# State-space stage of a four-layer model on one core: step size and weighted input moved from VectorE to ScalarE and GpSimd

## The chip, the cores and the metric

The kernel runs on one core of one Trainium2 chip. The metric is the device time of one launch in microseconds (us), taken as the median of several runs. TensorE is written PE, VectorE DVE, ScalarE ACT, GpSimd POOL and SyncE SP, as the profile writes them.

## The reference

The model has four layers on 2048 tokens of width 128 (4 sequences of 512): attention, a mixture of eight experts, a selective state-space layer, and a second mixture of experts. Each adds its input and ends in a layer norm. The change lies in the third layer, whose core is this:

```
x_act   = silu(causal_conv(x_in))
x_db    = einsum('ble,er->blr', x_act, W_x)
dt_lr, Bm, Cm = x_db[..., :64], x_db[..., 64:80], x_db[..., 80:]
delta   = softplus(einsum('blr,re->ble', dt_lr, W_dt) + b_dt)
A       = -exp(A_log)
...
dA = exp(d_t[..., None] * A)
h  = dA * h + (d_t * u_t)[..., None] * B_t[:, None, :]
y  = einsum('ben,bn->be', h, C_t)
...
y = (y + u * D) * silu(z);  out = y @ W_out
```

There are 256 inner channels and 16 states per channel. `delta` is the step size; `d_t * u_t`, the step size times the activated input, is here called the weighted input.

## The kernel before, in words

The inner channels lie on the 128 partitions in two halves, so one sequence (a "batch" `b`, 0 to 3) is a tile of 128 x 1024: two halves of 512 time steps. For each batch the kernel walks over the 16 states `j`; `n = 16 b + j` numbers all 64 of them. One state takes four engines, each with its own stream of instructions, held together by semaphores:

- ACT, `decay` (L926): `dA` = exp(A times the step size), two instructions of 512 columns, into one of two buffers. It may start when the scan two states back has ended (`st_set`).
- DVE, `state` (L1326, L1333): `dbu` = weighted input times the spread row of B (into PSUM), and then the scan over time, which writes the state into one of two buffers `st`.
- POOL, `states` (L1454): `hc` = state times the spread row of C, into one of four buffers.
- PE, `add_up` (L690): adds `hc` to the running sum over states in PSUM.

SP loads the spread rows of B and C, four slots deep; a slot is loaded again when POOL has finished with it (L400).

Within the 16 states of batch `b` the rest of the layer for batch `b + 1` is woven in at fixed states: `turn_xn`, `convolve`, `project_z`, `project_low` (at j = 10), `project_dt` (at j = 11) on PE; `activate`, `activate_z`, `take_low` (j = 10), `soft_parts` (j = 11), `soft_log` (j = 12) on ACT. So is the tail of batch `b - 1`: `gate_sum` (j = 1), `project_out`, `add_residual`, `apply_norm`, `turn_normed` (j = 8), `route_out` (j = 9). The order is written out by hand in the functions `states` of the engines; each engine works strictly in that order.

The step size of the next batch is softplus(p) = max(p, 0) + log(1 + exp(-|p|)), with p in two PSUM banks (`LOOSE`, banks 0 and 3). `soft_parts` forms |p|, the exponential, 1 + it and what was lost in that sum; `soft_log` takes the logarithm; POOL's `lost_part` (L1442, L1444, after its state 13) joins the logarithm and the lost part. Then at the batch's end, after the scan of state 15, DVE runs `hand_over` (L1300: max(p, 0) plus that) and `weigh_input` (L1305: step size times `xa`, into PSUM as `du`). Only then does it begin state 0 of the next batch.

## Time and profile before

| what | us |
|---|---|
| median of 3 runs (781.17 to 784.58) | 783.93 |
| the profiled execution, its own time | 779.94 |
| its span in the profile | 778.2 |
| DVE busy in the span | 427.5 (55%) |
| PE busy | 585.1 (75%) |
| ACT busy | 328.1 (42%) |
| POOL busy | 353.5 (45%) |

The numbers of instructions and their times below come from that one profiled execution; times are counted from its span's start. The state-space states run from about 287 to 546 us of it. A stretch in which an engine is busy nearly all the time bounds the stage; idle time of the other engines costs nothing there. A row of the timeline gives the start, the duration, the engine, the line, the operation, and in brackets how long the engine had been idle before and who released it.

### The profile page before, as it was taken

The page shows a single profiled execution, that of the slowest core. Times are in us where ns is not written, and L with a number is a line of the kernel's source. Part 1 is how long each engine was busy: PE and PEld are TensorE (multiplying, and loading weights), DVE is VectorE, ACT ScalarE, POOL GpSimd, SP SyncE. Part 2 cuts the span into 40 slices and gives each one's busy share as a digit, 9 for nine tenths or more (in the row PEclk, how much of TensorE's full clock was granted, in tenths as well). Part 3 has the DMA queues.
Part 4 walks back from the last instruction along what each step waited for, and adds up shares of the span by engine and source line. Part 5 has one row for each costly group of instructions (what it writes and reads, how often), then busy time and mean ns, then how long its engine had stood idle before and what let it go on. Part 6 is the DMA issues. An engine that isn't in the chain of part 4 may idle for free.

```text
span 778.2 us, 9134 instructions
## 1 busy us (share of the span) xinstructions
PE 585.1 (75%) x2522; PEld 345.9 (44%) x2523; DVE 427.5 (55%) x725; ACT 328.1 (42%) x578; POOL 353.5 (45%) x279
## 2 busy tenths in 40 slices
PE   6886897878785738849777895575588899999930
PEld 4754575555553313314323341231344666666620
DVE  2345561000012669999999999998257333332336
ACT  3433334434443365763874674342122244434410
POOL 1001225566652306685677666566100356555423
PEclk9998799999998669999997987989799999999975
DMA  3513001111113933433443343342000111111131
GB/s 108 170 36 123 14 13 36 38 39 40 37 33 89 390 113 136 135 125 136 137 151 117 127 164 108 108 157 73 14 1 1 24 35 41 35 36 34 33 112 55
DMA packets 35133, 65.58 MB, mean 84 GB/s; under 512 B 6111, under 2 KB 23207, under 8 KB 34464
## 3 DMA queue, kind: packets, MB, share of 16 engines
q1 hardware_dynamic: 29824, 51.19, 19.6%
q0 software_dynamic: 4992, 9.32, 4.6%
q10 hardware_dynamic: 288, 4.72, 1.6%
q8 instruction: 14, 0.23, 0.1%
q14 instruction: 15, 0.12, 0.0%
HBM read 57.60 MB, written 8.52 MB: 85 GB/s over the span
## 4 chain that ended last, share of the span: by engine, by line
PE 43%; issue 15%; DVE 15%; POOL 11%; ACT 8%; another core or an unknown queue 4%; DMA 2%; POOLq 1%; SPq 0%; DVEq 0%; ACTq 0%
PE ps L597 8%; PE ps L578 8%; DVE wide L1333 7%; POOL wide L1454 5%; PE ps L580 4%; POOL w L1454 4%; PE ps L532 4%; PE ps L589 4%; ACT work L926 3%; PE ps L690 2%; PE ps L518 2%; PE ps L522 2%; PE ps L523 2%; PE ps L632 1%
## 5 line engine op out<-in xcount | busy, mean ns | idle before, releaser
L1333 DVE TENSOR_TENSOR_SCAN wide<-work,ps 128x1024 f32<-128x1024 f32 x64 | 146.2, 2284 | 3.6 <-ACT work L926 1.8
L926 ACT ACTIVATE work<-work,a_neg 128x512 f32<-128x512 f32 (+1 forms) x128 | 84.5, 712 | 105.6 <-DVE wide L1333 85.3
L1477 POOL DMA_INDIRECT xin<-xn_rows,source x78 | 76.1, 975 | 110.2 <-DVE dest L1150 76.6
L1483 POOL DMA_INDIRECT y_choice<-yout,dest x78 | 78.9, 1012 | 86.6 <-ACT yout L753 62.7
L1454 POOL TENSOR_TENSOR wide<-wide,w 128x1024 f32<-128x1024 f32 x32 | 75.5, 2361 | 70.0 <-DVE wide L1333 70.0
L690 PE MATMUL ps<-w,ident 128*128 128x512 f32 x128 | 70.6, 685 | 28.5 <-POOL w L1454 28.5
L1454 POOL TENSOR_TENSOR w<-wide,w 128x1024 f32<-128x1024 f32 x32 | 77.4, 2422 | 32.1 <-DVE wide L1333 32.1
L1175 DVE COPY xT<-ps 128x128 f32<-128x128 f32 x78 | 22.7, 291 | 120.3 <-PE ps L572 68.5
L690 PE MATMUL ps<-wide,ident 128*128 128x512 f32 x128 | 65.7, 637 | 26.2 <-POOL wide L1454 26.2
L1326 DVE TENSOR_TENSOR ps<-ps,w 128x1024 f32<-128x1024 f32 x64 | 78.9, 1233 | 7.1 <-DVE wide L1333 0.9
L1180 DVE TENSOR_TENSOR wide<-wide,ps 128x512 f32<-128x512 f32 x39 | 26.8, 688 | 75.3 <-ACT wide L818 56.6
L597 PE MATMUL ps<-w,wide 128*128 x312 | 44.4, 287 | 18.9 <-ACT yout L753 17.0
L589 PEld LDWEIGHTS ps<-ident,wide 128*128 128x128 f32 x312 | 38.9, 142 | 42.1 <-issue 40.6
L690 PEld LDWEIGHTS ps<-w,ident 128*128 128x128 f32 x128 | 25.8, 215 | 67.2 <-POOL w L1454 44.3
L753 ACT ACTIVATE wide<-ps 128x512 f32<-128x512 f32 x78 | 46.4, 595 | 19.4 <-remote 10.2
L690 PEld LDWEIGHTS ps<-wide,ident 128*128 128x128 f32 x128 | 23.3, 193 | 62.4 <-POOL wide L1454 40.7
L818 ACT ACTIVATE wide<-ps 128x512 f32<-128x512 f32 x39 | 23.3, 597 | 65.2 <-PE ps L580 53.7
L597 PEld LDWEIGHTS ps<-w,wide 128*128 128x128 f32 x312 | 39.1, 197 | 23.5 <-issue 23.5
L589 PE MATMUL ps<-ident,wide 128*128 128x128 f32 x312 | 47.5, 275 | 0.1
L578 PE MATMUL ps<-w,xT 128*128 x78 | 42.6, 629 | 3.3 <-DVE xT L1175 2.0
L597 PE MATMUL ps<-wd,wide 128*128 x312 | 41.8, 277 | 2.4 <-ACT yout L753 2.2
L578 PE MATMUL ps<-wg,xT 128*128 x78 | 41.2, 610 | 1.4 <-DVE xT L1175 1.1
(231 smaller groups left out, 928.4 us busy)
## 6 DMA issues: line engine op xcount, KB each, us to landing
w<-bc_rows SPq DMA_DIRECT2D x64, 512.0 KB, 3.6
w<-in_w ACTq DMA_DIRECT2D x2, 2304.0 KB, 9.0
w<-y_choice SPq DMA_DIRECT2D x16, 256.0 KB, 3.6
wg<-in_wg SPq DMA_DIRECT2D x1, 2304.0 KB, 10.4
wu<-in_wu SPq DMA_DIRECT2D x1, 2304.0 KB, 15.4
wd<-in_wd SPq DMA_DIRECT2D x1, 2304.0 KB, 20.4
xin<-xn_rows,source POOLq DMA_INDIRECT x78
y_choice<-yout,dest POOLq DMA_INDIRECT x78
```

The lines of the kernel that those rows point to most:

```text
L532: last = mm_(ps[:, 2 + b % 2, q * P:(q + 1) * P], sT[b % 2][:, j, q * P:(q + 1) * P], wc[:, NE * HID + j * D:NE * HID + (j + 1) * D], star ...
L578: last = mm_(bank(hbank[0] + p), xT[p][:, :], wa[:, ds(e, HID)], start=True, stop=True)
L589: last = tr(ps[:, 2 + p, j * P:(j + 1) * P], hs[p][:, j * P:(j + 1) * P], ident[:, :])
L597: last = mm_(bank(1, D), hT[p][:, j * P:(j + 1) * P], wc[:, ds(e + j * D, D)], start=(j == 0), stop=(j == HB - 1))
L690: last = mm_(bank(6 + h), ident[:, :], hc[j % 4][:, h, :], start=False, stop=(j == NS - 1))
L753: return A(dst, src, ACT.Copy, **kw)
L926: last = A(dA[j % 2][:, h, lo:S], delta[:, h, lo:S], ACT.Exp, scale=a_neg[:, j + h * NS:j + h * NS + 1])
L1326: V.tensor_tensor(dbu, du, bc_all[j % 4][:, 0:S].unsqueeze(1).to_broadcast([P, EH, S]), ALU.mult)\
L1333: V.tensor_tensor_scan(st[j % 2].rearrange("p h t -> p (h t)"), dA[j % 2].rearrange("p h t -> p (h t)"), dbu.rearrange("p h t -> p (h t)") ...
L1454: G.tensor_tensor(hc[j % 4], st[j % 2], bc_all[j % 4][:, S:2 * S].unsqueeze(1).to_broadcast([P, EH, S]), ALU.mult).then_inc(hc_set, 1)
L1477: G.indirect_dma_start(out=xin[i % 4][:, :], out_offset=None, in_=xn_rows, in_offset=bass.IndirectOffsetOnAxis(ap=source[:, i:i + 1], axis ...
L1483: G.indirect_dma_start(out=y_choice, out_offset=bass.IndirectOffsetOnAxis(ap=dest[:, y:y + 1], axis=0), in_=yout[y % 4][:, :], in_offset=N ...
```

## The change

For batches 1 to 3 DVE no longer forms the step size and the weighted input. ACT writes max(p, 0) into `delta` (two `Relu` instructions inside `soft_parts`). POOL does four steps of `step_size`, one behind each of its states 11, 12, 13 and 14: lost part, its sum with the logarithm, `delta += ` that, and `u1 = delta * xa`. ACT copies `u1` into `du` (`take_du`) after the first decay of the new batch, and DVE's state 0 waits for that copy. There are two `delta` buffers and three `st` buffers. `project_low`, `project_dt`, `take_low`, `soft_parts` and `soft_log` move two states earlier, `turn_normed` and `route_out` four states later. Batch 0 keeps its old path.

```diff
-        delta = area(7176, EH, S)
+        delta = [area(7176, EH, S), area(10248, EH, S)]
...
+        st.append(halves_in(w1, 3 * EH * S))
...
             def turn_xn(x):
                 pe.wait_ge(xn_set, x + 1)
-                if x > 0:
-                    pe.wait_ge(delta_set, x)
+                if x == 1:
+                    pe.wait_ge(delta_set, 1)
+                if x >= 2:
+                    pe.wait_ge(relu_set, x - 1)
+                if x >= 3:
+                    pe.wait_ge(*nT_set[1].at(x - 2))
...
-                    if after and j == 8:
+                    if before and j == 8:
+                        project_low(b + 1)
+                    if before and j == 9:
+                        project_dt(b + 1)
+                    if after and j == 12:
                         turn_normed(b - 1)
-                    if after and j == 9:
+                    if after and j == 13:
                         route_out(b - 1)
-                    if before and j == 10:
-                        project_low(b + 1)
-                    if before and j == 11:
-                        project_dt(b + 1)
...
                 else:
+                    for h in range(EH):
+                        last = A(delta[x % 2][:, h, :], bank(LOOSE[h]), ACT.Relu)
+                    last.then_inc(relu_set, 1)
                     steps.link(A(u1, u2, ACT.Identity, bias=1.0))
...
+            def take_du(x):
+                act.wait_ge(step_set, x)
+                act.wait_ge(dbu_set, x * NS)
+                cp(du, u1).then_inc(du_set, 1)
...
                 decay(b * NS, 0)
+                if after:
+                    take_du(b)
...
-                    if after and j == 8:
+                    if before and j == 8:
+                        take_low(b + 1)
+                    if before and j == 9:
+                        soft_parts(b + 1)
+                    if before and j == 10:
+                        soft_log(b + 1)
+                    if after and j == 13:
                         router(1, b - 1, LOOSE[0])
...
+                if n >= NS and j == 0:
+                    dve.wait_ge(du_set, n // NS)
...
-                if n >= 2:
-                    dve.wait_ge(hc_set, n - 1)
-                V.tensor_tensor_scan(st[j % 2].rearrange("p h t -> p (h t)"),
+                if n >= 3:
+                    dve.wait_ge(hc_set, n - 2)
+                V.tensor_tensor_scan(st[n % 3].rearrange("p h t -> p (h t)"),
...
-                if before:
-                    hand_over(b + 1)
-                    weigh_input(b + 1)
...
-            def lost_part(x):
+            def step_size(x):
 
                 pool.wait_ge(soft_one, x + 1)
                 link(G.tensor_tensor(u2, u2, u3, ALU.subtract))
+                yield
                 pool.wait_ge(soft_ln, x + 1)
-                G.tensor_tensor(u2, u2, u1, ALU.add).then_inc(soft_fix, 1)
+                link(G.tensor_tensor(u2, u2, u1, ALU.add))
+                yield
+                pool.wait_ge(relu_set, x)
+                G.tensor_tensor(delta[x % 2], delta[x % 2], u2, ALU.add).then_inc(delta_set, 1)
+                yield
+                pool.wait_ge(delta_set, x + 1)
+                G.tensor_tensor(u1, delta[x % 2], xa, ALU.mult).then_inc(step_set, 1)
+                yield
...
-                    if j == 13 and b < NB - 1:
-                        lost_part(b + 1)
+                    if 11 <= j < 15 and b < NB - 1:
+                        next(size)
```

How the streams stand at three places. The line numbers of the changed kernel are a little higher than those of the kernel before.

POOL, the end of batch 0, from state 11 on, before. Rows that write `wide` or `w1` from a state and `w2` are the `hc` products; those on `work` are the steps of the step size; the number behind `bc_loaded` is the state modulo 4.

```order
L1454 TENSOR_TENSOR w1<-wide,w2 128x1024 [waits bc_loaded3,y_sum,st_set]
L1454 TENSOR_TENSOR wide<-wide,w2 128x1024 [waits bc_loaded0,y_sum,st_set]
L1454 TENSOR_TENSOR wide<-wide,w2 128x1024 [waits bc_loaded1,y_sum,st_set]
L1442 TENSOR_TENSOR work<-work 128x1024 [waits soft_one]
L1444 TENSOR_TENSOR work<-work 128x1024 [waits soft_ln,pool_step]
L1454 TENSOR_TENSOR w1<-wide,w2 128x1024 [waits bc_loaded2,y_sum,st_set]
L1454 TENSOR_TENSOR w1<-wide,w2 128x1024 [waits bc_loaded3,y_sum,st_set]
```

The same stretch of POOL in the changed kernel:

```order
L1471 TENSOR_TENSOR w1<-w1,w2 128x1024 [waits bc_loaded3,y_sum,st_set]
L1450 TENSOR_TENSOR work<-work 128x1024 [waits soft_one]
L1471 TENSOR_TENSOR wide<-wide,w2 128x1024 [waits y_sum,bc_loaded0,st_set,pool_step]
L1453 TENSOR_TENSOR work<-work 128x1024 [waits soft_ln]
L1471 TENSOR_TENSOR wide<-wide,w2 128x1024 [waits y_sum,bc_loaded1,st_set,pool_step]
L1456 TENSOR_TENSOR work<-work 128x1024 [waits relu_set]
L1471 TENSOR_TENSOR w1<-w1,w2 128x1024 [waits bc_loaded2,y_sum,st_set]
L1459 TENSOR_TENSOR work<-work 128x1024 [waits delta_set]
L1471 TENSOR_TENSOR w1<-wide,w2 128x1024 [waits bc_loaded3,y_sum,st_set]
```

Two steps have become four, and they stand singly behind the products of states 11 to 14 instead of together behind state 13.

DVE, from the last scan of batch 0 to the first of batch 1 (the scan is printed as SCALAR_TENSOR_TENSOR with `dA_set` among its waits), before:

```order
L1326 TENSOR_TENSOR ps<-ps,w2 128x1024 [waits st_set,bc_loaded3]
L1333 SCALAR_TENSOR_TENSOR wide<-work,ps 128x1024 [waits hc_set,dA_set,dbu_set]
L1300 SCALAR_TENSOR_TENSOR work<-ps,work 128x1024 [waits dA_set,soft_fix]
L1305 TENSOR_TENSOR ps<-work 128x1024 [waits delta_set]
L1326 TENSOR_TENSOR ps<-ps,w2 128x1024 [waits st_set,bc_loaded0,dve_step]
```

In the changed kernel:

```order
L1338 TENSOR_TENSOR ps<-ps,w2 128x1024 [waits st_set,bc_loaded2]
L1345 SCALAR_TENSOR_TENSOR w1<-work,ps 128x1024 [waits hc_set,dA_set,dbu_set]
L1338 TENSOR_TENSOR ps<-ps,w2 128x1024 [waits st_set,bc_loaded3]
L1345 SCALAR_TENSOR_TENSOR wide<-work,ps 128x1024 [waits hc_set,dA_set,dbu_set]
L1338 TENSOR_TENSOR ps<-ps,w2 128x1024 [waits du_set,st_set,bc_loaded0]
```

L1300 and L1305 are gone from DVE, and the first product of the batch waits for `du_set`, the copy by ACT.

ACT, the stretch from the decay ahead of `soft_parts` to the next decay but one, before (decay of state 12 first, batch 0):

```order
L926 ACTIVATE work<-work,a_neg 128x512 [waits st_set]
L926 ACTIVATE work<-work,a_neg 128x511
L901 ACTIVATE work<-ps 128x512 [waits delta_set,dl_ps]
L901 ACTIVATE work<-ps 128x512
L903 ACTIVATE work<-work 128x1024 [waits act_step]
L907 ACTIVATE work<-work 128x1024 [waits act_step]
L908 ACTIVATE work<-work 128x1024 [waits act_step]
```

In the changed kernel (decay of state 10 first):

```order
L940 ACTIVATE work<-work,a_neg 128x512 [waits st_set]
L940 ACTIVATE work<-work,a_neg 128x511
L907 ACTIVATE work<-ps 128x512 [waits delta_set,dl_ps]
L907 ACTIVATE work<-ps 128x512
L909 ACTIVATE work<-work 128x1024 [waits act_step]
L914 ACTIVATE work<-ps 128x512 [waits act_step]
L914 ACTIVATE work<-ps 128x512
L916 ACTIVATE work<-work 128x1024
L917 ACTIVATE work<-work 128x1024 [waits act_step]
```

The two `Relu` instructions (L914) stand inside `soft_parts`, with no load of an activation table around them, and the whole group stands two decays earlier than before.

## Rows read from the trace of the kernel before

**Rows 1.** Busy time by engine, 380 to 460 us: PE, PEld, DVE, ACT, POOL, granted clock, DMA.

```profile
380.00:460.00 80.00, 62.19 (x158) 27.87 (x159) 76.93 (x56) 51.31 (x76) 54.75 (x27) 0.89 0.42 139
```

**Rows 2.** Timeline of DVE at the end of batch 0: start, us, engine, line, operation.

```profile
329.34 2.29 DVE L1333 TENSOR_TENSOR_SCAN wide<-work,ps 128x1024 f32<-128x1024 f32 x1
...
343.98 2.29 DVE L1333 TENSOR_TENSOR_SCAN wide<-work,ps 128x1024 f32<-128x1024 f32 x1
346.18 1.20 DVE L1300 SCALAR_TENSOR_TENSOR work<-ps,work 128x1024 f32<-128x1024 f32 x1
347.41 2.10 DVE L1305 TENSOR_TENSOR ps<-work 128x1024 f32<-128x1024 f32 x1
349.55 1.23 DVE L1326 TENSOR_TENSOR ps<-ps,w 128x1024 f32<-128x1024 f32 x1
```

**Rows 3.** Timeline of DVE, batches 1 and 2 up to their boundaries.

```profile
354.63 1.23 DVE L1310 TENSOR_TENSOR w<-ps,work 128x1024 f32<-128x1024 f32 x1 [0.20 <-PE ps L690]
...
394.17 2.29 DVE L1333 TENSOR_TENSOR_SCAN wide<-work,ps 128x1024 f32<-128x1024 f32 x1
...
414.73 1.23 DVE L1326 TENSOR_TENSOR ps<-ps,w 128x1024 f32<-128x1024 f32 x1
...
459.19 2.29 DVE L1333 TENSOR_TENSOR_SCAN wide<-work,ps 128x1024 f32<-128x1024 f32 x1
...
471.87 2.29 DVE L1333 TENSOR_TENSOR_SCAN wide<-work,ps 128x1024 f32<-128x1024 f32 x1 [1.39 <-ACT work L926]
...
482.06 1.23 DVE L1326 TENSOR_TENSOR ps<-ps,w 128x1024 f32<-128x1024 f32 x1
```

**Rows 4.** Timeline of POOL: end of batch 0, and its last product of batch 3.

```profile
331.71 2.36 POOL L1454 TENSOR_TENSOR w<-wide,w 128x1024 f32<-128x1024 f32 x1 [1.30 <-DVE wide L1333]
...
339.02 2.37 POOL L1454 TENSOR_TENSOR wide<-wide,w 128x1024 f32<-128x1024 f32 x1 [1.31 <-DVE wide L1333]
341.34 2.36 POOL L1442 TENSOR_TENSOR work<-work 128x1024 f32<-128x1024 f32 x1
343.78 2.34 POOL L1444 TENSOR_TENSOR work<-work 128x1024 f32<-128x1024 f32 x1
346.07 5.65 POOL L1454 TENSOR_TENSOR w<-wide,w 128x1024 f32<-128x1024 f32 x2
...
543.39 2.34 POOL L1454 TENSOR_TENSOR w<-wide,w 128x1024 f32<-128x1024 f32 x1 [1.31 <-DVE wide L1333]
```

**Rows 5.** Groups of instructions, 290 to 565 us: count, busy us, mean ns, idle before.

```profile
L1333 DVE TENSOR_TENSOR_SCAN wide<-work,ps 128x1024 f32<-128x1024 f32 x64 | 146.2, 2284 | 3.6 <-ACT work L926 1.8
...
L912 ACT ACTIVATE work<-work 128x1024 f32<-128x1024 f32 x3 | 3.2, 1057 | 0.0
```

**Rows 6.** Timeline of ACT: `activate_z` in batches 0, 1, 2, and `soft_parts` and `soft_log` in batch 0.

```profile
316.02 1.09 ACT L887 ACTIVATE work<-ps 128x512 f32<-128x512 f32 x2
...
329.36 1.08 ACT L901 ACTIVATE work<-ps 128x512 f32<-128x512 f32 x2
...
333.62 1.32 ACT L926 ACTIVATE work<-work,a_neg 128x512 f32<-128x512 f32 x2
...
338.62 2.56 ACT L926 ACTIVATE work<-work,a_neg 128x512 f32<-128x512 f32 x4
...
381.35 1.08 ACT L887 ACTIVATE work<-ps 128x512 f32<-128x512 f32 x2
...
446.36 1.08 ACT L887 ACTIVATE work<-ps 128x512 f32<-128x512 f32 x2
```

**Rows 7.** Timeline of PE: `project_low` in batch 0; a state's sum in batch 2.

```profile
321.31 1.88 PE L649 MATMUL ps<-work,w_x 128*96 128x512 f32 x4
...
452.35 3.66 PE L690 MATMUL ps<-w,ident 128*128 128x512 f32 x4
```

**Rows 8.** The spread rows' loads on SP's queue: count, KB each, us from issue to landing.

```profile
w<-bc_rows SPq DMA_DIRECT2D x64, 512.0 KB, 3.6
```

**Rows 9.** Busy time by engine, 450 to 455 us (columns as in rows 1).

```profile
450.00:455.00 5.00, 5.00 (x12) 2.88 (x12) 4.76 (x4) 2.67 (x6) 3.13 (x2) 0.50 0.78 219
```

More of the change, by code:

```diff
@@ L663, in project_out @@
                 pe.wait_ge(yg_set, b + 1)
-                pe.wait_ge(delta_set, min(b + 2, NB))
+                pe.wait_ge(relu_set, min(b + 1, NB - 1))
+                if b > 0:
+                    pe.wait_ge(*logits_set[1].at(b))
                 for q in range(QT):
@@ L672, in turn_normed @@
                 pe.wait_ge(*normed_set[1].at(b + 1))
-                pe.wait_ge(zs_set, min(b + 3, NB) * EH)
+                pe.wait_ge(relu_set, min(b + 2, NB - 1))
+                if b > 0:
+                    pe.wait_ge(*nT_set[1].at(b))
                 for q in range(QT):
@@ L925, in decay @@
                     lo = 1 if h else 0
-                    last = A(dA[j % 2][:, h, lo:S], delta[:, h, lo:S], ACT.Exp, scale=a_neg[:, j + h * NS:j + h * NS + 1])
+                    last = A(dA[j % 2][:, h, lo:S], delta[n // NS % 2][:, h, lo:S], ACT.Exp, scale=a_neg[:, j + h * NS:j + h * NS + 1])
                 last.then_inc(dA_set, 1)
@@ L945, in states @@
                         activate_z(b + 1)
-                    if after and j == 8:
-                        router(1, b - 1, LOOSE[0])
-                    if before and j == 10:
-                        take_low(b + 1)
-                    if before and j == 11:
-                        soft_parts(b + 1)
-                    if before and j == 12:
-                        soft_log(b + 1)
+                    if before and j == 8:
[5 more added lines that the diff above has]
+                    if after and j == 13:
+                        router(1, b - 1, LOOSE[0])
             scale_rows(0)
@@ L1288, in _, with hand_over @@
                             w_in[:, 0:EI].unsqueeze(1).to_broadcast([P, KC, EI]), ALU.mult).then_inc(taps_set, 1)
-            def hand_over(x):
-                if x == 0:
-                    dve.wait_ge(soft_one, 1)
-                    link(V.scalar_tensor_tensor(out=u2, in0=u1, scalar=-1.0, in1=u2, op0=ALU.add, op1=ALU.subtract))
-                    dve.wait_ge(soft_ln, 1)
-                    link(V.tensor_tensor(u2, u3, u2, ALU.subtract))
-                else:
-                    dve.wait_ge(soft_fix, x)
-                    dve.wait_ge(dA_set, x * NS)
-                V.scalar_tensor_tensor(out=delta, in0=ps[:, LOOSE[0]:LOOSE[1] + 1:LOOSE[1] - LOOSE[0], :], scalar=0.0, in1=u2,
+            def hand_over():
+                dve.wait_ge(soft_one, 1)
+                link(V.scalar_tensor_tensor(out=u2, in0=u1, scalar=-1.0, in1=u2, op0=ALU.add, op1=ALU.subtract))
+                dve.wait_ge(soft_ln, 1)
+                link(V.tensor_tensor(u2, u3, u2, ALU.subtract))
+                V.scalar_tensor_tensor(out=delta[0], in0=ps[:, LOOSE[0]:LOOSE[1] + 1:LOOSE[1] - LOOSE[0], :], scalar=0.0, in1=u2,
                                        op0=ALU.max, op1=ALU.add).then_inc(delta_set, 1)
-            def weigh_input(x):
-                dve.wait_ge(delta_set, x + 1)
-                link(V.tensor_tensor(du, delta, xa, ALU.mult))
+                dve.wait_ge(delta_set, 1)
+                link(V.tensor_tensor(du, delta[0], xa, ALU.mult))
             def gate_sum(b):
@@ L1345, in between @@
                             add_residual(b - 1)
-                        if after and j == 10:
+                        if after and j == 15:
                             take_logits(1, b - 1, LOOSE[1])
                     state(b * NS + j, j, between)
-                if before:
-                    hand_over(b + 1)
-                    weigh_input(b + 1)
             combine(0, 0)
@@ L1359, in _ @@
             variances(0, 1)
[L1360 to L1361 removed]
+            hand_over()
             norm_group(0, 1)
```

12 lines of the change are left out of this document (4 added, 8 removed).

## The prediction

> **What bounds the kernel now.** I read the busy time by stretches first, then DVE's timeline across the three places where one batch ends and the next begins, then POOL, ACT and PE over the same places.
>
> In 380 to 460 us DVE is busy for 76.93 of 80 us, while POOL has 54.75 and ACT 51.31 [rows 1]. So the state-space stage is bound by DVE: one product and one scan per state. Its period is read from batch 0: the scan of state 11 starts at 329.34, that of state 15 at 343.98, which is 14.64 for four states or 3.66 us each [rows 2]. Had DVE gone straight on from the last scan, the next product would have begun at 346.37 (343.98 plus 2.39, the scan and its gap). It began at 349.55, since the 1.20 us of L1300 and the 2.10 us of L1305 stand in between [rows 2]. A boundary thus costs 3.18 us, and there are three. The reader is to see there what the change can win at most, and the number that matters from here on: the time from the scan of state 11 to the first product of the next batch. It is 349.55 - 329.34 = 20.21 in batch 0 [rows 2], 414.73 - 394.17 = 20.56 in batch 1 and 482.06 - 459.19 = 22.87 in batch 2, where a scan also waited 1.39 us for ACT [rows 3].
>
> **What is removed from DVE** is those two instructions in each of three batches. That alone would be worth about 10 us. The question is who is late next, because state 0 now waits for POOL's four steps and ACT's copy.
>
> **POOL's chain.** POOL's product of a state starts 0.07 us after the scan's end: state 11's scan ends at 331.63 and the product starts at 331.71 [rows 2, 4]. It lasts 2.36, so POOL has 1.30 us free per state [rows 4], and each step is as long as a product: 2.36 and 2.34 for L1442 and L1444 [rows 4]. In the change POOL alternates product, step, product, step from state 11 to 14, and then the weighted input is ready. The distance from one start to the next is 2.32 (339.02 to 341.34), 2.44 where an instruction waits for the step before it (341.34 to 343.78), and 2.29 otherwise (343.78 to 346.07) [rows 4]. By the order the eight are: 2.32, 2.44, 2.32, 2.44, 2.32, 2.29, 2.32, and the last with its own 2.36: together 18.81 us. DVE needs 14.64 for its four states. POOL, which had slack, becomes the engine that is late, and the lateness falls on the boundary.
>
> **ACT's copy** of the weighted input into PSUM has no row before. The nearest is an ACT instruction of the same 128 x 1024 from SBUF, 1057 ns [rows 5]; I take 1.06, plus 0.05 us to start and 0.08 until DVE has it: 1.19. Its bounds are 0 (hidden) and 2.10, DVE's own write of the same tensor beside POOL [rows 2]; over three batches that is 3.2 us down or 3.1 up. The decay ahead of it costs nothing: it needs POOL's third step only and fits beside product 14 and step four.
>
> **ACT before the chain.** The work of `soft_parts` comes two states earlier, and is no longer loosely placed. PE's `project_low` waits for the second half of `activate_z`, which ends at 316.02 + 1.09 = 317.11 in batch 0 [rows 6]. Then come three groups on PE of 1.88 us [rows 7], `project_low`, one state's sum and `project_dt`: 5.64, so ACT can start `soft_parts` at 322.80. That group took 4.26 us from its start to the next decay (329.36 to 333.62) and gets two `Relu` more, as two PSUM reads of 512 columns, 1.08 [rows 6]: 5.34. I count `Relu` from the same shape; it cannot be free, and its upper end is once more 1.08. The decay of state 11 then starts at 328.14 and takes 1.33; with 0.08 to DVE the scan of state 11 starts at 329.55 instead of 329.34, 0.21 late. The next decay comes 5.00 us after this one, with the logarithm and two table loads between (333.62 to 338.62 [rows 6]), so scan 12 starts 5.00 after scan 11 instead of 3.66. That does not add up with POOL's lateness: it runs beside product 11 and the first step, and holds product 12 only 0.24 us back (5.00 against 2.32 + 2.44). In batch 1 the anchor is 381.35 + 1.08 = 382.43 [rows 6]; the same sum gives 394.86 for the scan that stood at 394.17 [rows 3], 0.69 late. Batch 2 is the same distance apart (446.36 and 459.19 [rows 3, 6]): 0.70 late.
>
> **The sum.** From the actual start of scan 11 to the next product: 2.29 scan [rows 5], 0.07, 18.81, 0.24 and 1.19, together 22.60.
> Batch 0: 0.21 + 22.60 - 20.21 = +2.60.
> Batch 1: 0.69 + 22.60 - 20.56 = +2.73, less the 0.20 that DVE waited at `gate_sum` at the start of this batch [rows 3], since PE's last sums now end earlier against DVE: +2.53.
> Batch 2: 0.70 + 22.60 - 22.87 = +0.43, since it had lost time before.
> Together +5.56 us.
>
> **Edits at nothing.** The third state buffer removes no wait that shows: the scans idled 3.6 us in all, and not for POOL's product [rows 5]; it lets POOL be late without holding a scan. Without it that cover would be gone at the first scans of a batch, whose products POOL still owes. The second `delta` buffer lets POOL write while the old decays still read. Loads of spread rows behind POOL's late product 15 go out about 4 us later, land in 3.6 [rows 8], and are wanted only three states on. `turn_normed` and `route_out` come later, but what they feed, the second expert layer, starts after batch 3, whose own tail is not moved. L1305 no longer slows POOL's products (5.65 us for two [rows 4], where two take 4.7); POOL's owed product 15 then lies beside an idle DVE.
>
> **Weighed against a rule.** POOL's instruction of this size takes 2.34 us even where DVE does nothing, after the last scan [rows 4]. The Trainium skill, page "GPSIMD Engine Reference", section 3.1, gives 4497 ns for a two-input fp32 operation of 2048 columns, and section 4.1 says not to use GpSimd for elementwise work that VectorE can do. Half of it, an estimate from that page, is 2.25 us: eight times 0.1 less, and the sum would be +3.2 instead of +5.6. I take the rows.
>
> **The result.** The sum is made against the profiled execution, 779.94, which gives 785.5. The median of the runs is 783.93, which is 4.0 above that execution, while the runs themselves lie 3.4 apart; the change adds the same stretch to either, so I forecast 783.93 + 5.56 = **789.5 us**. A measurement of this kernel can tell about 0.5% (3.9 us) from no change.
>
> **Rivals.**
> *The clock falls in the middle of a batch.* In 450 to 455 us the granted clock was 0.50 of 2.4 GHz, the 1.2 GHz level [rows 9], after PE had waited for `activate_z`, and a state's sum took 3.66 instead of 1.88 [rows 7]. If it falls between `activate_z` and `project_dt`, two groups take 1.78 longer each, and all of it, 3.56, falls on the decay of state 11 and so on the chain: 793.1. For it: it happened in batch 2. Against: not in batches 0 and 1, with the same wait.
> *ACT is in time.* If `soft_parts` does not hold the decays of states 11 and 12 (PE's groups overlap, or the decays run earlier), 0.21 + 0.69 + 0.70 and three times 0.24 go: 2.32 less, 787.2, which is within 0.5%. For it: in batch 0 only 0.21 is missing. Against: in batch 2 ACT was late already before [rows 3].
> *POOL keeps pace, and it is faster.* The place is the eight instructions behind scan 11. If they are shorter than I read them, the boundary shrinks eight times as fast in each batch. The change breaks even at 5.56 / 24 = 0.23 less each, about 2.1 us. With ACT's 1.34 at scan 12 DVE begins the next product 17.03 + 1.34 = 18.37 after scan 11 at best, so POOL would have to need 1.85 us each; then the boundary is gone, and against now 20.21 - 0.21 - 18.37 = 1.63, 1.50 + 0.20 and 3.80 are won: 7.1, so 776.8. For it: the profile calls POOL's spans rough, and a product grew when L1305 ran beside it. Against: the distances between starts say the same as the durations. A short step on this way, 0.1 less each, gives 787.1; the rows, 2.34 to 2.37 throughout, leave it 0.02, which I count with the case before. That step is what the Trainium skill, "GPSIMD Engine Reference", section 3.1, would have.
> That the change does not do what it says is excluded by the streams: the four steps and the copy stand where the diff puts them.
>
> **How the numbers follow.** The forecast has 0.55, the clock 0.17, ACT in time 0.17, POOL keeping pace 0.11. In the forecast's own case the spread of the runs takes a tenth to the other side of 0.5%. Slower: nine tenths of 0.55, and the 0.17 of the clock, 0.66. Within 0.5%: the rest of it and 0.17, 0.23. Faster: 0.11. The range runs from 784.5 (ACT in time, less the runs' spread, or the copy hidden) to 795.0 (the clock, and 1.9 of the copy's upper end); it leaves out the faster case.
>
> **What would show it.** In the new profile: POOL without a gap from product 11 to step four; DVE idle about 5 us before each batch's first product, with ACT's copy as what ended it; scans 11 and 12 waiting for ACT by some 0.2 to 0.7 and 1.3 us; the copy near 1.06 us. It would be wrong if POOL idles between its steps, if DVE passes the boundary without a wait, or if the steps wait for ACT instead of following one another.

## The result, and the profile after

| what | us |
|---|---|
| changed kernel, median of 20 runs (781.57 to 793.46) | 788.41 |
| kernel before in the same comparison, median of 20 runs (773.78 to 784.58) | 780.51 |
| ratio, with its 95% interval | 1.0092 [1.0065, 1.0119] |
| profiled execution of the changed kernel, its own time and its span | 788.32, 786.4 |
| DVE busy in that span | 416.8 |

It is slower, by 0.92%, or 7.2 us of the 780.51. The ratio is formed from the fast runs (one of the changed kernel's 20, 793.46 us, lies over 1.5% above its fastest and is left out) and is not the quotient of the two medians, which would be 1.0101. DVE has 10.7 us less to do than before (427.5), and the time still grows. So DVE must stand idle for longer than it was relieved. The waits of DVE in the stage show where; the columns are the engine and line that wait, what they wait for, us in total, times, and the longest. Changed kernel, 285 to 560 us:

```profile
DVE ps L1338 <- ACT ps L759: 12.8, 3, 4.4
DVE wide L1345 <- ACT work L940: 5.0, 4, 1.9
DVE w L1345 <- ACT work L940: 1.4, 1, 1.4
DVE w L1320 <- PE ps L696: 4.5, 1, 4.5
```

The first row is new: three first products of a batch (L1338) wait 12.8 us for ACT's copy (L759). The scans (L1345) wait 6.4 us for ACT's decays where they waited 1.8 before [rows 5]. The last row is the end of batch 3, which was there before and is not touched.

**The books of the stage.** I take the stage from the start of its first scan to the start of the last `gate_sum`, by DVE's timeline. Before:

```profile
288.73 2.29 DVE L1333 TENSOR_TENSOR_SCAN wide<-work,ps 128x1024 f32<-128x1024 f32 x1
...
547.80 1.23 DVE L1310 TENSOR_TENSOR w<-ps,work 128x1024 f32<-128x1024 f32 x1 [4.50 <-PE ps L690]
```

After:

```profile
288.63 2.29 DVE L1345 TENSOR_TENSOR_SCAN wide<-work,ps 128x1024 f32<-128x1024 f32 x1
...
554.17 1.23 DVE L1320 TENSOR_TENSOR w<-ps,work 128x1024 f32<-128x1024 f32 x1 [4.50 <-PE ps L696]
```

That is 259.07 before and 265.54 after: +6.47 us. The groups of DVE in the stage (count, busy us, mean ns, idle time before) close the account. Before, beside the scans of [rows 5]:

```profile
L1326 DVE TENSOR_TENSOR ps<-ps,w 128x1024 f32<-128x1024 f32 x64 | 78.9, 1233 | 7.1 <-DVE wide L1333 0.9
L1305 DVE TENSOR_TENSOR ps<-work 128x1024 f32<-128x1024 f32 x3 | 7.2, 2416 | 0.1
...
L1300 DVE SCALAR_TENSOR_TENSOR work<-ps,work 128x1024 f32<-128x1024 f32 x3 | 3.6, 1198 | 0.0
```

After:

```profile
L1345 DVE TENSOR_TENSOR_SCAN wide<-work,ps 128x1024 f32<-128x1024 f32 x43 | 98.2, 2284 | 6.1 <-ACT work L940 5.0
L1338 DVE TENSOR_TENSOR ps<-ps,w 128x1024 f32<-128x1024 f32 x64 | 78.9, 1233 | 20.2 <-ACT ps L759 12.8 <-DVE wide L1345 0.9 <-DVE w L1345 0.5
...
L1345 DVE TENSOR_TENSOR_SCAN w<-work,ps 128x1024 f32<-128x1024 f32 x21 | 48.0, 2284 | 2.0 <-ACT work L940 1.4
```

Products and scans last to the nanosecond what they lasted. Gone are 7.2 + 3.6 = 10.8 us of work. New are 20.2 - 7.1 = 13.1 us of idle time before products and 6.1 + 2.0 - 3.6 = 4.5 before scans; `gate_sum` lost its 0.2 [rows 3], and L1305 its 0.1. Together 17.3 - 10.8 = 6.5, the growth of the stage. The profiled spans differ by 8.2; the other 1.7 us lie outside the stage, where the time varies from run to run (the last section).

**The three boundaries.** DVE's timeline in the changed kernel, to be laid beside [rows 2, 3]:

```profile
329.24 2.29 DVE L1345 TENSOR_TENSOR_SCAN w<-work,ps 128x1024 f32<-128x1024 f32 x1
...
334.13 2.29 DVE L1345 TENSOR_TENSOR_SCAN wide<-work,ps 128x1024 f32<-128x1024 f32 x1 [1.27 <-ACT work L940]
...
345.11 2.29 DVE L1345 TENSOR_TENSOR_SCAN wide<-work,ps 128x1024 f32<-128x1024 f32 x1
...
351.74 1.23 DVE L1338 TENSOR_TENSOR ps<-ps,w 128x1024 f32<-128x1024 f32 x1 [4.34 <-ACT ps L759]
...
397.96 2.29 DVE L1345 TENSOR_TENSOR_SCAN wide<-work,ps 128x1024 f32<-128x1024 f32 x1 [1.93 <-ACT work L940]
...
420.67 1.23 DVE L1338 TENSOR_TENSOR ps<-ps,w 128x1024 f32<-128x1024 f32 x1 [4.08 <-ACT ps L759]
...
465.38 2.29 DVE L1345 TENSOR_TENSOR_SCAN wide<-work,ps 128x1024 f32<-128x1024 f32 x1 [0.41 <-ACT work L940]
...
488.07 1.23 DVE L1338 TENSOR_TENSOR ps<-ps,w 128x1024 f32<-128x1024 f32 x1 [4.42 <-ACT ps L759]
```

From the scan of state 11 (329.24, 397.96, 465.38) to the next batch's first product it is now 22.50, 22.71 and 22.69 us, where it was 20.21, 20.56 and 22.87. DVE had finished its last scan of batch 0 at 347.40 and stood until 351.74.

ACT's copy is named as the releaser, but the copy is short. POOL's timeline over the same stretch shows whom ACT had waited for:

```profile
331.61 2.35 POOL L1471 TENSOR_TENSOR w<-w 128x1024 f32<-128x1024 f32 x1 [1.31 <-DVE w L1345]
333.91 2.36 POOL L1450 TENSOR_TENSOR work<-work 128x1024 f32<-128x1024 f32 x1
336.55 2.35 POOL L1471 TENSOR_TENSOR wide<-wide,w 128x1024 f32<-128x1024 f32 x1 [0.28 <-POOL work L1450]
...
348.20 2.35 POOL L1459 TENSOR_TENSOR work<-work 128x1024 f32<-128x1024 f32 x1
350.50 2.36 POOL L1471 TENSOR_TENSOR w<-wide,w 128x1024 f32<-128x1024 f32 x1
```

And ACT's:

```profile
350.58 1.03 ACT L759 ACTIVATE ps<-work 128x1024 f32<-128x1024 f32 x1 [3.27 <-POOL work L1459]
```

POOL's eight instructions run with no gap but one of 0.28 from 331.61 to 350.55 (step four, L1459, ends there), and its product of state 15 is still owed at 350.50. ACT had been idle for 3.27 us when that step ended. So the reader goes back two links from DVE: the row of the wait names ACT, and ACT's own row names POOL.

### The profile page after: what moved, and what is told of

Its sections match the earlier page's. It is cut to its first block, busy times and chain, and to the rows that moved or that the text cites. A ratio compares the mean times of both kernels' runs of the same rounds, so it can differ in the third digit from the quotient of the medians.

```text
span 786.4 us, 9142 instructions
## 1 busy us (share of the span) xinstructions
PE 598.5 (76%) x2522; PEld 352.6 (45%) x2523; DVE 416.8 (53%) x719; ACT 334.1 (42%) x587; POOL 365.4 (46%) x285
## 4 chain that ended last, share of the span: by engine, by line
PE 42%; DVE 20%; ACT 15%; issue 10%; POOL 5%; another core or an unknown queue 4%; DMA 2%; POOLq 0%; SPq 0%; DVEq 0%; ACTq 0%
PE ps L580 8%; PE ps L599 8%; DVE wide L1345 8%; ACT work L940 6%; PE ps L591 4%; PE ps L582 4%; PE ps L534 4%; DVE w L1345 4%; PE ps L520 2%; PE ps L524 2%; PE ps L525 2%; DVE ps L1338 1%; PE ps L638 1%; PE ps L653 1%
## 5 line engine op out<-in xcount | busy, mean ns | idle before, releaser
L1345 DVE TENSOR_TENSOR_SCAN wide<-work,ps 128x1024 f32<-128x1024 f32 x43 | 98.2, 2284 | 6.1 <-ACT work L940 5.0
L1338 DVE TENSOR_TENSOR ps<-ps,w 128x1024 f32<-128x1024 f32 x64 | 78.9, 1233 | 20.2 <-ACT ps L759 12.8
L696 PE MATMUL ps<-wide,ident 128*128 128x512 f32 x128 | 71.5, 694 | 14.9 <-POOL wide L1471 14.9
L1471 POOL TENSOR_TENSOR wide<-wide,w 128x1024 f32<-128x1024 f32 x22 | 51.9, 2359 | 48.6 <-DVE wide L1345 47.8
L1471 POOL TENSOR_TENSOR w<-wide,w 128x1024 f32<-128x1024 f32 x21 | 49.6, 2361 | 23.3 <-DVE wide L1345 23.3
L759 ACT ACTIVATE wide<-ps 128x512 f32<-128x512 f32 x78 | 46.5, 596 | 20.0 <-remote 11.7
L696 PEld LDWEIGHTS ps<-wide,ident 128*128 128x128 f32 x128 | 27.2, 223 | 57.7 <-issue 29.9
L1345 DVE TENSOR_TENSOR_SCAN w<-work,ps 128x1024 f32<-128x1024 f32 x21 | 48.0, 2284 | 2.0 <-ACT work L940 1.4
```

The lines of the kernel that those rows point to most:

```text
L696: last = mm_(bank(6 + h), ident[:, :], hc[j % 4][:, h, :], start=False, stop=(j == NS - 1))
L759: return A(dst, src, ACT.Copy, **kw)
L1338: V.tensor_tensor(dbu, du, bc_all[j % 4][:, 0:S].unsqueeze(1).to_broadcast([P, EH, S]), ALU.mult)\
L1345: V.tensor_tensor_scan(st[n % 3].rearrange("p h t -> p (h t)"), dA[j % 2].rearrange("p h t -> p (h t)"), dbu.rearrange("p h t -> p (h t)") ...
L1471: G.tensor_tensor(hc[j % 4], st[n % 3], bc_all[j % 4][:, S:2 * S].unsqueeze(1).to_broadcast([P, EH, S]), ALU.mult).then_inc(hc_set, 1)
```

## The experiments

Two explanations stood against each other for the boundary. One is the prediction's (theory 1 in the expectations): four steps of 2.35 us placed where POOL has 1.30 us free per state run up a debt of about 1.05 us each, and POOL reaches the boundary late. The other looks at the parts on ACT: its copy with the wait for it, and the longer `soft_parts`, which makes the scans 11 and 12 late. All diffs are against the changed kernel, except where one is named. The table gives what each run showed; the stage is measured as above (before 259.07, changed 265.54), and the waits are those of DVE in us: before the first products of a batch, before the three `gate_sum` of batches 0 to 2, and before scans (all for ACT: in e3 and e7 the profile puts one wait of 1.1 down to POOL, but that scan needs a product that had ended several microseconds before, while ACT's decay ended 0.09 and 0.08 us ahead of the scan).

| kernel | ratio to before, 95% | median | stage | first products | `gate_sum` | scans |
|---|---|---|---|---|---|---|
| changed | 1.0092 [1.0065, 1.0119] | 788.41 | 265.54 | 12.8 | 0 | 6.4 |
| e1, steps one state earlier | 0.9974 [0.9941, 1.0007] | 776.68 | 255.72 | 0.5 | 2.2 | 6.2 |
| e2, product without the wait | 1.0128 [1.0067, 1.0189] | 791.71 | 265.09 | 0 | 11.6 | 6.5 |
| e3, Relu later | 1.0145 [1.0084, 1.0207] | 787.04 | 265.21 | 13.6 | 0 | 5.3 |
| e4, weighed on VectorE | 1.0002 [0.9973, 1.0031] | 780.81 | 258.66 | 0 | 0.2 | 6.7 |
| e5, two state buffers | 1.0108 [1.0040, 1.0176] | 779.93 | 265.59 | 12.7 | 0 | 6.3 |
| e6, three steps | 0.9997 [0.9966, 1.0028] | 777.82 | 257.10 | 0 | 0.2 | 10.0 |
| e7, one earlier, Relu later | 0.9976 [0.9944, 1.0008] | 771.91 | 256.38 | 2.5 | 3.6 | 3.6 |
| e8, two earlier, Relu later | 0.9964 [0.9932, 0.9995] | 772.60 | 256.02 | 0 | 4.1 | 5.0 |
| e9, e8 and `gate_sum` later | 0.9987 [0.9959, 1.0016] | 779.14 | 254.58 | 0 | 0 | 7.9 |
| e10, e9 and the norm later | 0.9941 [0.9912, 0.9969] | 774.01 | 253.14 | 0 | 0 | 4.5 |

The kernel before stood at 779.38 beside e1, e2, e4 and e6, at 774.56 beside e3, e5, e7 and e8, and at 778.49 beside e9 and e10, so medians of different groups are compared by their ratios only.

### e1: POOL's four steps one state earlier

```diff
-                    if 11 <= j < 15 and b < NB - 1:
+                    if 10 <= j < 14 and b < NB - 1:
```

> POOL's four steps stand behind its products of states 10 to 13 instead of 11 to 14; nothing else differs from the change. Theory 1 (POOL's chain of eight instructions and ACT's copy set the boundary): the weighted input is ready one state, 3.66 us, earlier in each batch, so DVE's waits of 4.34, 4.08 and 4.42 us before the three first products shrink to under 1 us each; about 10.5 us less than the change, 778 us, a little faster than the kernel before. Theory 2 (ACT's lateness at the scans of states 11 and 12 is the loss, and the boundary only takes it up): the same time as the change, 788 us, with the waits at the boundary as long as they were.

This is one number in POOL's stream; the copy, the wait for it, and ACT's work stand where they stood. The stage is 9.82 us shorter than in the changed kernel. DVE's timeline at the first boundary:

```profile
349.85 1.23 DVE L1338 TENSOR_TENSOR ps<-ps,w 128x1024 f32<-128x1024 f32 x1 [0.51 <-ACT ps L759]
...
356.45 1.23 DVE L1320 TENSOR_TENSOR w<-ps,work 128x1024 f32<-128x1024 f32 x1 [1.72 <-PE ps L696]
```

The wait of 4.34 is 0.51, and there is none at the other two boundaries, though the copy is still there; the scans wait as before. So the place of POOL's steps makes the loss, not the copy. The 1.72 before `gate_sum` is in part POOL's debt again, one place further on: PE's last sum of a batch needs POOL's product of state 15, which ended at 353.27 here. The larger part is PE itself: its last two sums took 5.40 us together, the granted clock being 0.69 in 350 to 355 us, while at the other two boundaries the last sum took 1.98 and DVE waited 0.23 and 0.22.

### e2: the first product without the wait

```diff
-                if after:
-                    take_du(b)
...
-                if n >= NS and j == 0:
-                    dve.wait_ge(du_set, n // NS)
```

> Leaves out ACT's copy and DVE's wait for it: all batches use the weighted input of batch 0, all other work is done. It shows what the boundary costs at most. Theory 1: the three waits, 12.8 us together, go and nothing takes their place; scans 11 and 12 still wait for ACT by 1 to 3 us a batch; 775 to 776 us. Theory 2, or any theory in which POOL being behind holds DVE in another place too: less than half of it, over 782 us.

(So that nothing is overwritten, `soft_parts` now also waits for POOL's last step of the batch before, which had ended some 40 us earlier.) This was a miss. The wait is gone, the stage is not shorter (265.09), and the time is not either. DVE's timeline, last scan of batch 0, first product, first `gate_sum`:

```profile
347.38 2.29 DVE L1343 TENSOR_TENSOR_SCAN wide<-work,ps 128x1024 f32<-128x1024 f32 x1
349.78 1.23 DVE L1336 TENSOR_TENSOR ps<-ps,w 128x1024 f32<-128x1024 f32 x1
...
358.60 1.22 DVE L1320 TENSOR_TENSOR w<-ps,work 128x1024 f32<-128x1024 f32 x1 [3.94 <-PE ps L696]
```

POOL's step four and its product of state 15:

```profile
350.48 2.35 POOL L1457 TENSOR_TENSOR work<-work 128x1024 f32<-128x1024 f32 x1
352.79 2.35 POOL L1469 TENSOR_TENSOR w<-wide,w 128x1024 f32<-128x1024 f32 x1
```

PE's sum of that product:

```profile
355.19 3.37 PE L696 MATMUL ps<-w,ident 128*128 128x512 f32 x4 [2.64 <-POOL w L1469]
```

Counted from the first scan of the stage (290.90 here), the product of the new batch starts at 58.88 instead of 63.11, 4.23 earlier. But `gate_sum` starts at 67.70 instead of 67.91: all but 0.21 has been given back two states later. DVE reads the sum over 16 states there, and the sixteenth term is POOL's product behind step four. The sum on PE then took 3.37 us instead of 1.88 [rows 7], while the granted clock was 0.66 of 2.4 GHz in 355 to 360 us; in the other two batches it took 3.60 and 3.11. So of the 11.6 us of waits at `gate_sum` about 4 are PE's slow sums and the rest is POOL's lateness. In the changed kernel these sums were as slow (3.38, 3.54 and 3.19), but DVE came too late to wait for them. This is the useful lesson of the study: DVE meets POOL's lateness in two places a few microseconds apart, and removing the first wait alone uncovers the second.

### e4: the weighted input formed on VectorE again

POOL keeps three steps; DVE forms `du` behind its last scan, and there is no copy.

```diff
-                pool.wait_ge(delta_set, x + 1)
-                G.tensor_tensor(u1, delta[x % 2], xa, ALU.mult).then_inc(step_set, 1)
-                yield
...
+                if before:
+                    dve.wait_ge(delta_set, b + 2)
+                    link(V.tensor_tensor(du, delta[(b + 1) % 2], xa, ALU.mult))
```

> POOL does three steps, behind states 11 to 13; DVE forms the weighted input itself at the boundary, as in the kernel before, and ACT's copy is gone. Theory 1: POOL's third step ends about 1.5 us before DVE's last scan does, so a boundary costs DVE only its own instruction, 1.2 us, or 2.1 where POOL runs beside it: 2.2 to 3.0 us less per batch than the change, 780 to 782 us. Theory 2: DVE's extra instruction is added to a boundary that was not POOL's doing, 3.6 to 6.3 us more, 792 us or above.

The stage is 6.88 us shorter than in the changed kernel, 2.3 per batch, as expected; against the kernel before the time is the same (1.0002). DVE's timeline at the first boundary, behind the last scan (346.69 to 348.98), shows the added instruction (L1360) and the product (L1334), and ahead of them the same instruction as it runs for batch 0 (L1313), while POOL is idle:

```profile
284.29 1.23 DVE L1313 TENSOR_TENSOR ps<-work 128x1024 f32<-128x1024 f32 x1
...
348.90 2.03 DVE L1360 TENSOR_TENSOR ps<-work 128x1024 f32<-128x1024 f32 x1
350.97 1.23 DVE L1334 TENSOR_TENSOR ps<-ps,w 128x1024 f32<-128x1024 f32 x1
```

POOL's product of state 15 beside it:

```profile
349.80 3.34 POOL L1467 TENSOR_TENSOR w<-wide,w 128x1024 f32<-128x1024 f32 x1
```

Two things follow. Half of the move (the step size itself) is worth nothing at these places, since 1.2 us of L1300 saved per batch come back as waits of scans (6.7 against 1.8; 2.13 of it is one scan in batch 2, where the granted clock was 0.66 in 449 to 454 us, see e6; the weighing itself got shorter, 2.07 for 2.42 on the mean). And the other half, the weighted input, is what cost the changed kernel its time: 2.35 of POOL in a chain that is already late, plus the copy, for 2.07 of DVE.

### e6: one POOL step less

```diff
-                link(G.tensor_tensor(u2, u2, u1, ALU.add))
-                yield
```

> Leaves out POOL's second step (the logarithm is not added to the step size); the other three stand behind states 11 to 13 and ACT copies as in the change. It measures the price of one POOL instruction and of its place. Theory 1: the chain has six instructions instead of eight up to the weighted input, 4.7 us less, so DVE's wait at the boundary goes to about 0: 12 us less in all, 776 us. Theory 2: no change, 788 us.

With three steps there is no wait before a first product; DVE's timeline at the first boundary shows last scan and product end to end:

```profile
342.58 2.29 DVE L1345 TENSOR_TENSOR_SCAN wide<-work,ps 128x1024 f32<-128x1024 f32 x1
344.96 1.23 DVE L1338 TENSOR_TENSOR ps<-ps,w 128x1024 f32<-128x1024 f32 x1
```

The stage is 8.44 shorter, and 12 were expected. The missing 3.6 stand before scans 11 and 12, which waited 10.0 us for ACT instead of 6.4. What made ACT late there is PE: `project_low`, which ACT's `soft_parts` has to wait for, took 3.12, 3.27 and 3.54 us in the three batches, with a granted clock of 0.58, 0.56 and 0.53 in 313 to 316, 378 to 381 and 443 to 446 us. In the changed kernel it took 1.96, 3.48 and 1.96. In batch 0:

```profile
312.83 3.12 PE L653 MATMUL ps<-work,w_x 128*96 128x512 f32 x4 [2.18 <-ACT work L893]
```

Which batches run long differs from run to run: batch 1 in the changed kernel, in e2, e5 and e7, batch 2 in e1 and e4, batches 1 and 2 in e3 and e8, none in e9 and e10. Why the clock fell in all three here stays open; no run shows that this edit does it. So POOL's debt is confirmed by a second road (one step fewer instead of an earlier place), its size less exactly.

### e5: two state buffers

```diff
-        st.append(halves_in(w1, 3 * EH * S))
...
-                if n >= 3:
-                    dve.wait_ge(hc_set, n - 2)
-                V.tensor_tensor_scan(st[n % 3].rearrange("p h t -> p (h t)"),
+                if n >= 2:
+                    dve.wait_ge(hc_set, n - 1)
+                V.tensor_tensor_scan(st[n % 2].rearrange("p h t -> p (h t)"),
```

> The change with two state buffers instead of three, so a scan waits for POOL's product of two states before. By the prediction's own words (the third buffer lets POOL be late without holding a scan) the first scans of batches 1 to 3 would wait for products that POOL still owes, 1 us or more per batch. By the rows of the change no scan comes so early: the first scan of batch 1 starts at 353.00 and POOL's product of state 14 ended at 348.25; then there is no difference, 788 us.

Nothing changes: the stage is 265.59 against 265.54, and no scan waits for POOL. At the first boundary:

```profile
345.21 1.23 DVE L1337 TENSOR_TENSOR ps<-ps,w 128x1024 f32<-128x1024 f32 x1 [4.34 <-ACT ps L758]
```

The third buffer does nothing in the changed kernel. DVE, held at the first product, never comes so far ahead of POOL that it would need one.

### e3: the two Relu out of `soft_parts`

The three lines of the `Relu` loop go from `soft_parts` into a function `positive`, which ACT runs one or more states later; POOL needs its result for step three only.

```diff
+                    if before and j == 12:
+                        positive(b + 1)
```

> The change with ACT's two Relu after the decay of state 13 instead of inside soft_parts; POOL's steps as in the change. Theory 1: scans 11 and 12 wait about 1 us less in each batch and the first product of the next batch waits about 1 us more, since POOL's chain is as long as before; at most 2.5 us less than the change, 786 us. Theory 2: the waits at the boundary stay near 4.3 us and the time falls by 3.2 us or more, to 785 us or below. The split between the waits tells them apart, not the time.

In batch 0 the scan of state 12 waits 0.30 instead of 1.27, but the first product then waits 5.12 instead of 4.34, as DVE's timeline shows:

```profile
351.60 1.23 DVE L1342 TENSOR_TENSOR ps<-ps,w 128x1024 f32<-128x1024 f32 x1 [5.12 <-ACT ps L759]
```

The stage is nearly as long as before the edit (265.21 against 265.54). ACT's lateness at scan 12 cost almost nothing by itself while POOL was later still: up to the first product of batch 1 the edit won 0.20 us. Scan 11 is another matter, since POOL's chain starts from it: in batch 1 it waited 1.05 instead of 1.93, and that batch is 0.87 shorter. In batch 2 `project_low` took 3.65 us instead of 1.96, and that batch is 0.74 longer; so the equal lengths are in part chance. (The ratio, 1.0145, is if anything higher than the changed kernel's; the intervals overlap.)

### e7 and e8: both edits together

e7 is e3 with the steps behind states 10 to 13; e8 has the steps behind states 9 to 12 and `positive` at j = 11.

```diff
-                    if 11 <= j < 15 and b < NB - 1:
+                    if 9 <= j < 13 and b < NB - 1:
...
+                    if before and j == 11:
+                        positive(b + 1)
```

> POOL's four steps behind states 10 to 13, Relu after the decay of state 13. Theory 1: the chain ends where it does with the steps one state earlier, so DVE comes to the boundary about 1 us sooner and waits there or at gate_sum for what it no longer waits at scans 11 and 12: about the same as with the steps one state earlier alone, 775 to 777 us. Theory 2: 3.2 us less than that, 773 us or below.

> POOL's four steps stand behind its products of states 9 to 12, and ACT's two Relu stand after the decay of state 12 instead of inside soft_parts. Theory 1, as the last runs leave it (POOL must have caught up by the end of the batch: its late product of state 15 holds PE's sum and DVE's gate_sum just as the late weighted input holds the first product): neither the first product of a batch nor gate_sum waits any more than in the kernel before (0.2 us), scans 11 and 12 wait about 1.1 us less per batch than in the change; 13 to 15 us less than the change, 773 to 775 us, 0.7 to 0.9% faster than the kernel before. Theory 2 (ACT's lateness is the loss and follows soft_parts): at most the 3.2 us of the Relu, 785 us.

e7 stands where e1 does (stage 256.38 against 255.72). In e8 no first product waits. It is faster than the kernel before by 0.36% [0.05, 0.68], half of what was expected. DVE's waits in e8, 280 to 560 us, say what is late next:

```profile
DVE w L1324 <- PE ps L696: 8.6, 4, 4.5
...
DVE wide L1349 <- ACT work L942: 3.6, 4, 1.4
```

Of the 8.6 before `gate_sum`, 4.5 are the end of batch 3; 4.1 are new (1.46, 1.15 and 1.48 in the three batches). PE's sum of product 13 ran at a low clock, and the sums of 14 and 15 stand behind it; at the first boundary:

```profile
343.37 3.05 PE L696 MATMUL ps<-wide,ident 128*128 128x512 f32 x4 [2.63 <-POOL wide L1475]
```

This sum took 3.05, 3.57 and 3.67 us in the three batches instead of 1.88 [rows 7]; the granted clock was 0.50 in 345 to 347, 409 to 412 and 474 to 477 us. With POOL early enough, PE is the next engine behind.

### e9 and e10: what is late next moved too

e9 is e8 with `gate_sum` one state later (`j == 2` instead of 1). e10 moves `apply_norm` in ACT's stream from j = 6 to j = 11 as well, and the store behind it on SP from j = 12 to 15.

> POOL's steps behind states 9 to 12, Relu after the decay of state 12, and DVE's gate_sum one state later (behind the product of state 2). Theory 1, second part (gate_sum waits for PE's last sum because DVE now arrives 3 us sooner than in the kernel before): the three waits of 1.46, 1.15 and 1.48 us at gate_sum go; up to 1 us of them may come back at add_residual, which now follows more closely. 3 to 4 us less than with the same steps and gate_sum in its place: 0.8% faster than the kernel before. Rival: PE's sums are late whatever the place (the sum of the next batch starts after gate_sum, so all of it moves), and the wait shows at add_residual or in POOL's products: no difference, 0.3 to 0.4% faster than the kernel before.

> The same, with ACT's apply_norm of the batch before after the decay of state 12 instead of state 7, and SP's store of its rows three loads later. With POOL no longer late, ACT's lateness at the scans of states 11 and 12 (2.5 us in batch 1, 2.2 in batch 2 with gate_sum in its old place) lies on the path for the first time. If so, the 1.64 us of apply_norm taken out of ACT's full stretch cut these waits by about 1.6 us in batches 1 and 2: about 3 us less than the run beside it, 1.1 to 1.2% faster than the kernel before. If those waits are set by PE (project_low waiting for activate_z, project_dt) and not by ACT's load, they stay and the time is that of the run beside it.

DVE's waits in e9, 280 to 560 us:

```profile
DVE wide L1349 <- ACT work L942: 5.2, 6, 1.4
DVE w L1324 <- PE ps L696: 4.5, 1, 4.5
DVE w L1349 <- ACT work L942: 2.7, 3, 1.4
```

In e10:

```profile
DVE pre L1331 <- PE ps L671: 3.4, 2, 2.1
...
DVE wide L1349 <- ACT work L942: 2.4, 3, 1.4
DVE w L1349 <- ACT work L942: 2.1, 2, 1.4
```

In e9 the 4.1 us before `gate_sum` are gone, but the scans wait 7.9 instead of 5.0; new are waits of 0.73 and 0.52 at scans 7 and 9 of batches 1 and 2. The 0.73 comes from the edit itself, by way of PE: the sum of the new batch starts after `gate_sum` in PE's order, PE idled 2.97 us for it in batch 1, the convolution behind it came later, and the second half of ACT's `activate` waited 2.77 us for that, ahead of the decay of state 7. So the rival in the expectation was right in part. The 0.52, and the 1.13 at scan 11, stand behind `apply_norm` (1.63 us) in ACT's stream. The stage is only 1.4 us shorter than e8's, where 3 to 4 were expected, and in time e9 can't be told from the kernel before: inconclusive.

e10 takes `apply_norm` out of that stretch: the waits at scans 9 and 11 are gone, the 0.73 stays. The scans wait 3.3 less than in e9; 1.29 of it comes back before `add_residual` of batch 2 (in the row of L1331), and the stage is 1.44 shorter, about half of the 3 expected. e10 beats both kernels: 0.9941 [0.9912, 0.9969], a stage 5.93 us shorter than before and 12.4 shorter than the change. Moving the two instructions off DVE was thus worth something, about half of the 10.8 us that they take, but only with POOL's steps, the `Relu`, `gate_sum` and `apply_norm` moved along. No run moves `gate_sum` and `apply_norm` in the kernel before; its own waits at these places, 0.2 and 1.8 us, bound what that could win.

## Why the prediction was right

The forecast was 789.5 us, made as 5.56 us on a base of 783.93, which is a ratio of 1.0071; measured were 788.41 and 1.0092 [1.0065, 1.0119]. That the two times lie 1.1 us apart is in part luck: the base, a median of three runs, was 3.4 above the 780.51 that 20 runs gave, and the forecast difference was 1.6 below the measured 7.2; the two errors point opposite ways. The number to hold against 5.56 is the stage's +6.47. By the prediction's steps:

- **POOL's chain.** 18.81 and 0.24 of wait, 19.05, were predicted; it took 18.94 in batch 0 (331.61 to 350.55), with waits of 0.28 and then 0.40 in batches 1 and 2. The whole way from scan 11 to the next product was to be 22.60 and was 22.50, 22.71 and 22.69. This is the step that carried the sign, and e1 and e6 show that it is POOL: one state's place, or one step less, takes the wait away.
- **The rule weighed.** With the estimate of 2.25 us from the Trainium skill's "GPSIMD Engine Reference", section 3.1, the sum would have been +3.2. The steps measured 2.357 to 2.359 on the mean, as the rows of before had them, so the rows were the better source.
- **ACT's copy.** 1.06 was taken from a copy that stays in SBUF; it took 1028 ns. The two `Relu` took 1.08 together, as was taken (324.69 to 325.77 in batch 0); 594 ns is the mean of one, and the two overlap. By form, in the stage of the changed kernel:

```profile
L914 ACT ACTIVATE work<-ps 128x512 f32<-128x512 f32 x6 | 3.3, 594 | 0.1
...
L759 ACT ACTIVATE ps<-work 128x1024 f32<-128x1024 f32 x3 | 3.1, 1028 | 9.8 <-POOL work L1459 9.8
```

- **Scan 12** was to wait 1.34; it waited 1.27, 1.39 and 1.39, and as predicted that did not add to POOL's lateness (e3).
- **Scan 11** is the term that was mis-sized. Predicted were 0.21, 0.69 and 0.70 late, measured 0, 1.93 and 0.41. In batch 1 the price came from PE. Busy time of PE, PEld, DVE, ACT, POOL, then granted clock and DMA, and PE's timeline of `project_low`:

```profile
385.00:390.00 5.00, 5.00 (x10) 2.02 (x9) 4.83 (x4) 4.01 (x7) 3.50 (x2) 0.75 0.55 161
```

```profile
384.37 3.48 PE L653 MATMUL ps<-work,w_x 128*96 128x512 f32 x4 [2.88 <-ACT work L893]
```

  After 2.88 us of waiting for `activate_z`, `project_low` took 3.48 instead of 1.88, the granted clock being 0.75 over those five microseconds. This is the rival of the falling clock, in part: one group ran long and not two, and the price was 1.93 - 0.69 = 1.24 us, not 3.56. Which batches it hits, and how many, differs from run to run (see e6), so this part of the stage's growth is not fixed. (The rival's counter-argument, the same wait in batches 0 and 1 of the kernel before, holds for batch 1 only: there PE waited 2.97 us for `activate_z`, in batch 0 it did not.)
- **The sum.** To the first product of batch 3 the predicted 2.60, 2.53 and 0.43 came out as 2.29, 3.75 and 0.07, together 6.11 for 5.56: scan 11 makes nearly all of the difference in batch 1. After that another 0.36 came in batch 3, where one more product than before waits some 0.46 us for the scan ahead of it; the prediction had no term for it.
- **Rivals.** That POOL keeps pace would have needed 1.85 us for an instruction that takes 2.36. That ACT is in time held for scan 11 of batch 0 alone.
- **Three remarks fell**, though none changed the sum. "POOL's owed product 15 then lies beside an idle DVE" treated that product as covered; e2 shows that it bounds `gate_sum` nearly as hard as step four bounds the first product. The third state buffer, said to cover POOL's lateness at the first scans of a batch, does nothing (e5). And a boundary of the kernel before was read as 3.18 us, three times. The third cost 4.14, because L1305 took 3.05 there; the sum has this in its 22.87.

## What to carry to other kernels

An engine that is idle a third of the time can still be late: compare the length of the moved step with the slack of one period (2.35 against 1.30 us here), count the debt over the periods in which the steps are placed, and ask whether it is paid before the point where somebody reads the result. If it is not, try an earlier place for the steps: here one state earlier turned a ratio of 1.0092 into 0.9974 [0.9941, 1.0007]. And before a wait is taken away, look for the next reader of the same late engine; if there is one close behind, the wait only moves.

## What the runs showed of the hardware that was not expected

The profiled executions differ mostly outside the stage that was changed. The span less the stage is 519.1 us in the profile of before (778.2 - 259.07), 520.9 in that of the change, and 509.5 (e5), 510.6 (e7), 518.3 (e10) and 524.9 (e2) in others, though none of the edits lies there. The stage itself repeated within 0.1 us in the one pair where an edit does nothing (265.54 and 265.59), with the slow `project_low` in the same batch. So a difference of one or two microseconds, which the whole time hides, can be read from the stage's length, but only after a look at which batches ran `project_low` at a low clock: each of these adds 1 to 2 us to the wait at scan 11, and they differ from run to run (e6).

In e4, DVE's product of two operands in SBUF (the weighing) took 2.03 us beside POOL, where the same instruction had taken 1.23 with POOL idle, and POOL's product beside it took 3.34 instead of 2.36; DVE's product with one operand in PSUM took 1.23 and slowed nothing. The Trainium skill, "GPSIMD Engine Reference", section 1, says that the two engines share their SBUF interfaces and contend where a VectorE instruction has two SBUF inputs. The trace agrees. The size is not fixed, and the traces say what sets it. At the third boundary of the kernel before, the weighing took 3.05 us, and POOL's two products there took 4.66, no longer than two take alone:

```profile
478.97 3.05 DVE L1305 TENSOR_TENSOR ps<-work 128x1024 f32<-128x1024 f32 x1
```

Counted from the end of the POOL product that was running when it began, DVE's instruction ended 1.08 us later at the first boundary of e4 (350.93 and 349.85), 1.09 at the third (483.06 and 481.97), and 1.09 here (482.02 and 480.93). So in these three cases it did its work behind that product and not beside it: the earlier in POOL's product it began, the longer it lasted. In e4 POOL's next product began while DVE was still at work and took 3.34 and 3.33; here its next product began only after DVE's instruction had ended, and took 2.36.
